# A fused vision block on eight cores: the order of a four-direction scan, and the last heads of an attention

## The chip, the cores and the metric

One Trainium2 chip, eight cores, one image of the batch per core; the cores exchange nothing. The metric is the device time in microseconds (us) of the slowest core. Engines: TensorE (PE, with PEld for its weight loads), VectorE (DVE), ScalarE (ACT), GpSimd (POOL), and SyncE, which issues the DMAs.

## The reference, cut to what matters

Four layers run one after the other on an image of 48 channels and 16 x 16 places: a windowed attention with an MLP, a convolution with an attention over all 256 places in 8 heads of 6 channels, a selective scan in four directions, and a hypercomplex mixing layer with an MLP. The change touches the second and the third.

```python
# layer 1, per head: 256 x 256 scores, softmax, weighing of v
attn = softmax(einsum('bhdn,bhdm->bhnm', q, k) * temperature)
out = einsum('bhnm,bhdm->bhdn', attn, v)
# layer 2: directions 0 (rows), 1 (columns), 2 and 3 (both reversed), 16 states per channel
dts, Bs, Cs = split(einsum('bkdl,kcd->bkcl', xs, x_proj_weight), [6, 22], axis=2)
delta = softplus(einsum('bkrl,kdr->bkdl', dts, dt_projs_weight) + bias)
def step(h, inp):
    u_t, d_t, B_t, C_t = inp
    h = exp(d_t[..., None] * A) * h + (d_t * u_t)[..., None] * B_t[:, :, None, :]
    return h, einsum('bkdn,bkn->bkd', h, C_t)
```

## The kernel before

All engines run streams written out by hand; the order in a stream is the order of the source, and semaphores (the table `S`) order the engines against each other. A core's image stands as two halves of 48 partitions, rows 0 to 47 (up) and 64 to 111 (down) of a tile.

**Second attention.** For each head `scores_less` (L726 issues its products) makes scores with the row maximum already taken off, ACT takes the exponential into `prob` (L1028), and `weigh` (L698) multiplies with v and adds up in one PSUM bank. The maxima come in pairs of heads: DVE reduces them (L1266), POOL splits each into two bf16 parts (L1430, L1432), PE transposes them into place (`less_maximum`, L711), and DVE or ACT copies the result to `q_less` (L1272, L1023). PE's order at the end is: weigh(0), scores of heads 4 and 5, weigh(1), transposes of heads 6 and 7, weigh(2), scores of 6 and 7, weigh(3) to weigh(7). Heads of even and odd number lie in the two halves of PE's rows.

**Scan.** The work is cut into 12 chunks (`NCHUNK`), 3 for each direction; a chunk holds 16 channels as 2 blocks (`CB`) of 8 channels x 16 states = 128 partitions with 256 steps each. For chunk n: PE replicates step sizes and inputs from channels to partitions into PSUM (`replicate`, L809: two products of 256 columns for the decays, two for the drives). The replicated value is a sum of two fp32r parts, the rounded value in one row half and the rest in the other, so one product over 112 rows adds them. ACT makes the decays by two exponentials (L1074), DVE multiplies the drive with B (`drive_in`, L1309) and runs the recurrence (`scan`, L1325), POOL multiplies the state with C (`weigh_states`, L442), and PE adds it to the output sum (`sum_states`, L816). The last chunk is scanned and weighed by DVE in two blocks (L1314, L438). Decays rotate over three PSUM banks, drives over two. Directions are taken one after the other, in the order 0, 1, 3, 2 (`TURN`). DVE makes drive n + 1 before scan n from chunk 3 on. B and C of a direction are replicated by PE (`replicate_bc`, L771) and copied out by ACT (L1046), those of the first direction's B by DVE. The rounding into two parts is done per direction: the high parts by ACT (L1061, L1063), POOL (L1459, L1466, L1468) or DVE, the low parts by POOL (L1448, L1454, L1461, L1464). Chunk 0 is replicated in fp32 without rounding (`replicate_first`, L789). `keep_clock` (L502) and `keep_clock_beside_y` (L837) are products with a zero tile that keep PE at work.

Of the kernel before, what the change touches and what calls it, by code (L numbers as in the profile page):

```python
# [28 lines left out]
SIDE = 16  # L29
# [79 lines left out]
def build(nc, drams, out):  # L109
    ctx = ExitStack()  # L110
    with ctx:
# [10 lines left out]
        def w(name, rows=slice(0, R), part=0, n=None):  # L122
# [88 lines left out]
        dl_hl = sb("dl_hl", [R, KDIR, TOK], F32R)  # L211
        du_hl = sb("du_hl", [R, KDIR, TOK], F32R)
# [30 lines left out]
            "dl_hi dl_lo_first dl_lo du_hi_first du_hi du_lo_first du_lo dl_rep du_rep dt_bias_set decay_set drive_set state_set weighed_set weighed_first last_weighed y_mm dl_hi_first dl_rep_first b_mm state_first decay_first signed_dve signed_pool "  # L243
# [14 lines left out]
        Y, DL_BANK, DU_BANK = 1, (2, 3, 6), (7, 0)  # L258
# [118 lines left out]
        TURN = (0, 1, 3, 2)  # L377

        def chunk(n):
            return TURN[n // NCB], n % NCB  # L380


        LAST = NCHUNK - 1

# [7 lines left out]
        def drive_block(i):  # L392

            return bank[DU_BANK[i]][:, i * TOK:(i + 1) * TOK]

        def restart_column(n):

            return TOK - (n // NCB >= 2)

        def moving_steps(d):  # L400

            return slice(1, TOK) if d < 2 else slice(0, TOK - 1)
# [22 lines left out]
        def copied_bc(engine_copy, turn, which):  # L425

            d = TURN[turn]
            if d % 2:
                dst = rep[:, d, which, :].rearrange("p (w s h) -> p s w h", s=2, w=SIDE)
                return engine_copy(dst, by_half(BC_BANK, which * HT).rearrange("p s (w h) -> p s w h", w=SIDE))  # L430
            return engine_copy(halves(rep[:, d, which, :]), by_half(BC_BANK, which * HT))
# [35 lines left out]

        def max_parts(g):
            return [numbers(0)[:, :, g * HG1:(g + 1) * HG1, i] for i in range(2)]

        def numbers(side):
# [6 lines left out]
            (dl_hl[32:64, :, :].bitcast(F32), 0.0), (du_hl[32:64, :, :].bitcast(F32), 0.0), (xn3[32:64, :, :], 0.0),  # L478
            (x_dup[32:64, :], 0.0), (dl_hl[:, 0:2, 0:1].bitcast(F32), 0.0), (dl_hl[:, 2:4, TOK - 1:TOK].bitcast(F32), 0.0))
# [18 lines left out]
        def _(pe):  # L498
# [203 lines left out]
            def less_maximum(g):  # L702

                pe.wait_ge(S["mx_mid"], g + 1)
                if g == 1:
                    pe.wait_ge(S["less_first"], 1)
                elif g:
                    pe.wait_ge(S["less_copied"], g - 1)
                for m in range(2):
                    at = (2 * g + m) * 64  # L710
                    mm = pe.transpose(bank[LESS][:, at:at + 64].bitcast(BF16), pair_block(m, 0, g), ident_b[:, :])  # L711
                mm.then_inc(S["less_mm"], 1)

            def scores_less(g):
# [5 lines left out]
                for h in range(g * HG1, (g + 1) * HG1):  # L720
# [40 lines left out]
            def replicate_bc(turn, parts=(0, 1)):  # L761
                d = TURN[turn]
                if turn == 1:
                    pe.wait_ge(S["b_first"], 1)
                    pe.wait_ge(S["c_first"], 1)
                elif turn:
                    pe.wait_ge(S["bc_copied"], turn - 1)
                for which in parts:
                    for half in range(2):
                        rows = half_rows[half]  # L770
                        mm = pe.matmul(bank[BC_BANK + half][:, which * HT:(which + 1) * HT],  # L771
                                       wrep[rows, (2 * half + which) * KDIR + d, :, :].rearrange("p a n -> p (a n)"), (xb, xbt)[d % 2][rows, :], start=True, stop=True)
                mm.then_inc(S["bc_mm" if 1 in parts else "b_mm"], 1)
# [9 lines left out]
            replicate_bc(0, (0,))  # L783
            keep_clock(1, 6)

            def replicate_first(which, i):

                src, to = ((delta, decay_block(0, i)), (du, drive_block(i)))[which]
                return pe.matmul(to, w("selr", half_rows[0], i, 128), src[half_rows[0], 0, :], start=True, stop=True)  # L789

            def replicate(n):

                d, q = chunk(n)
                for which in range(2):
                    if n == 1:
                        pe.wait_ge(S[("dl_lo_first", "du_lo_first")[which]], 1)
                    elif q == 0:
                        pe.wait_ge(S[("dl_lo", "du_lo")[which]], n // NCB)
                    if which:
                        pe.wait_ge(S["drive_set"], max(n, CB))  # L800
                    elif n == NDL - 1:
                        pe.wait_ge(S["state_first"], 1)
                    elif n >= NDL:
                        pe.wait_ge(S["state_set"], n - NDL + 1)
                    to = bank[DU_BANK[n % 2]] if which else decay_at(n)
                    steps_of = (dl_hl, du_hl)[which][:, d, :]
                    for i in range(CB):
                        e = q * CB + i
                        mm = pe.matmul(to[:, i * TOK:(i + 1) * TOK], selr[:, e * 128:(e + 1) * 128], column_major(steps_of) if d % 2 else steps_of, start=True, stop=True)  # L809
                    mm.then_inc(S[("dl_rep", "du_rep")[which]], 1)  # L810
# [19 lines left out]
            replicate_first(1, 0).then_inc(S["du_rep"], 1)  # L830
            replicate_first(1, 1).then_inc(S["du_rep"], 1)
            pe.wait_ge(S["delta_set"], 2)
            replicate_first(0, 1).then_inc(S["dl_rep"], 1)
# [5 lines left out]
            pe.wait_ge(S["selr_set"], 1)  # L839
            replicate(1)  # L840
            pe.wait_ge(S["b_first"], 1)
            replicate_bc(0, (1,))

            pe.wait_ge(S["skip_set"], 1)
            for z in range(2):
# [4 lines left out]
            replicate(2)  # L850
            keep_clock_beside_y()
            replicate_bc(1)
            for n in range(1, LAST):
                if n + 2 < NCHUNK:
                    replicate(n + 2)
                    keep_clock_beside_y()
                if n in (3, 6):
                    replicate_bc(n // 3 + 1)
                if n >= 2:
                    sum_states(n - 2)  # L860
# [68 lines left out]
        def _(act):  # L929
# [118 lines left out]
            def copy_bc(turn):  # L1048

                act.wait_ge(S["bc_mm"], turn + 1)  # L1050
                if TURN[turn] % 2:
                    copied_bc(act_copy, turn, 1)
                    copied_bc(act_copy, turn, 0).then_inc(S["bc_copied"], 1)
# [11 lines left out]
            def decays(n):  # L1065
                d, q = chunk(n)
                if n:
                    act.wait_ge(S["dl_rep"], n + 1)
# [623 lines left out]
```

## Time and profile before

| | us |
|---|---|
| median of 3 runs (lowest, highest) | 93.92 (93.91, 93.98) |
| the profiled execution | 94.03 |
| its span, slowest core (all cores) | 92.2 (91.4 to 92.2) |
| second attention, scores to last weigh | 39.2 to 47.4 |
| scan, first drive to first half scan of the last chunk | 53.37 to 73.37 |
| scan, last weighed block of VectorE ends | 75.5 |

Over the span PE is busy for 90%, DVE 66%, ACT 61%, POOL 44%; the granted clock of TensorE is 1.000 on every core and in all 40 slices, which is its upper level of 2.4 GHz. Times in the views are us from the first instruction of core 0, the slowest; the 1.8 us between the span and the execution's time lie outside it. A timeline row merges equal instructions that follow each other; the start of the next row less its own start is what the group took in the stream.

### The profile page before, as it was taken

The page shows a single profiled execution, that of the slowest core. Times are in us where ns is not written, and L with a number is a line of the kernel's source. Part 1 is how long each engine was busy: PE and PEld are TensorE (multiplying, and loading weights), DVE is VectorE, ACT ScalarE, POOL GpSimd, SP SyncE. Part 2 cuts the span into 40 slices and gives each one's busy share as a digit, 9 for nine tenths or more (in the row PEclk, how much of TensorE's full clock was granted, in tenths as well). Part 3 has the DMA queues.
Part 4 walks back from the last instruction along what each step waited for, and adds up shares of the span by engine and source line. Part 5 has one row for each costly group of instructions (what it writes and reads, how often), then busy time and mean ns, then how long its engine had stood idle before and what let it go on. Part 6 is the DMA issues. An engine that isn't in the chain of part 4 may idle for free.

```text
span 92.2 us, 1901 instructions; the slowest of 8 cores (91.4 to 92.2 us)
## 1 busy us (share of the span) xinstructions
PE 83.3 (90%) x680; PEld 52.4 (57%) x680; DVE 60.9 (66%) x176; ACT 56.5 (61%) x134; POOL 40.6 (44%) x67
## 2 busy tenths in 40 slices
PE   5999899998999998889998999998989997989880
PEld 2447232785568596325773778675757543477560
DVE  0043999997873667697107489999999974393611
ACT  5152854897679485839653986958285704473770
POOL 6992089910000120033000788989999950063000
PEclk9999999999999999999999999999999999999999
DMA  1899999000000000000000000000000000000000
GB/s 47 79 312 284 274 337 324 22 0 4 0 0 0 0 0 0 7 0 0 0 7 0 0 0 4 0 0 7 0 0 4 0 0 0 7 0 0 0 0 25
DMA packets 1127, 4.02 MB, mean 44 GB/s; under 512 B 247, under 2 KB 471, under 8 KB 1118
## 3 DMA queue, kind: packets, MB, share of 16 engines
q1 hardware_dynamic: 1118, 3.90, 15.1%
q8 instruction: 5, 0.08, 0.4%
q14 instruction: 4, 0.03, 0.1%
HBM read 3.85 MB, written 0.06 MB: 42 GB/s over the span
## 4 chain that ended last, share of the span: by engine, by line
PE 38%; DVE 26%; POOL 12%; ACT 10%; issue 6%; DMA 5%; SPq 1%; POOLq 0%; DVEq 0%
PE psum L502 5%; DMA in_qk<-w_qk 5%; PE psum L698 4%; DVE state L1325 4%; DVE nmx L1266 4%; POOL weighed L442 3%; PE psum L816 3%; ACT keep L965 3%; DVE dropped L1170 3%; PE psum L266 2%; PE psum L907 2%; DVE top_a L1165 2%; POOL weighed L438 2%; POOL du_hl L1454 2%; POOL dl_hl L1448 2%
## 5 line engine op out<-in xcount | busy, mean ns | idle before, releaser
L502 PE MATMUL psum<-idle 128*128 128x512 bf16 x74 | 23.6, 412 | 1.5 <-DVE idle L1117 1.0
L442 POOL TENSOR_TENSOR weighed<-state,rep 128x512 f32<-128x512 f32 x10 | 12.5, 1274 | 0.2
L1325 DVE TENSOR_TENSOR_SCAN state<-psum,drive 128x512 f32<-128x512 f32 x10 | 12.2, 1215 | 0.2
L1074 ACT ACTIVATE psum<-psum,a_col 128x256 f32<-128x256 f32 (+1 forms) x24 | 9.7, 448 | 2.6 <-PE psum L809 2.3
L502 PEld LDWEIGHTS psum<-idle 128*128 128x128 bf16 x74 | 6.9, 105 | 7.8 <-issue 2.6
L816 PE MATMUL psum<-weighed,in_scan 128*64 128x128 f32 x96 | 8.2, 288 | 1.3 <-POOL weighed L442 1.1
L816 PEld LDWEIGHTS psum<-weighed,in_scan 128*64 128x64 f32 x96 | 5.0, 135 | 4.3 <-POOL weighed L442 2.6
L1309 DVE TENSOR_TENSOR drive<-psum,rep 128x512 f32<-128x512 f32 x11 | 7.2, 666 | 0.0
L1421 POOL TENSOR_SCALAR xp<-scaled,halved,in_conv 48x128 f32<-48x128 f32 x2 | 1.0, 477 | 13.2 <-DVE scaled L294 13.1
L288 DVE TENSOR_TENSOR unit<-psum,root 112x128 f32<-112x128 f32 x6 | 1.8, 292 | 6.6 <-ACT root L274 6.6
L809 PE MATMUL psum<-dl_hl,selr 112*128 112x256 f32 x22 | 5.6, 339 | 0.0
L272 ACT ACTIVATE sq<-psum 112x128 f32<-112x128 f32 x4 | 1.1, 278 | 6.9 <-PE psum L816 2.9
L1266 DVE TENSOR_REDUCE nmx<-psum 128x4 f32<-128x1024 f32 (+1 forms) x5 | 4.9, 1004 | 0.7 <-PE psum L687 0.7
L1028 ACT ACTIVATE prob<-psum 128x512 f32<-128x512 f32 x8 | 4.5, 596 | 1.3 <-PE psum L726 1.1
L1430 POOL CAST wide<-nmx 128x4 bf16<-128x4 f32 x4 | 0.8, 201 | 8.8 <-DVE nmx L1266 8.8
L809 PE MATMUL psum<-du_hl,selr 112*128 112x256 f32 x22 | 4.5, 286 | 0.0
L274 ACT ACTIVATE root<-psum,in_norm 112x128 f32<-112x128 f32 x6 | 2.2, 368 | 3.6 <-PE psum L266 3.6
L698 PE MATMUL psum<-prob,v 128*64 128x128 f32 x64 | 4.4, 279 | 0.0
L809 PEld LDWEIGHTS psum<-dl_hl,selr 112*128 112x128 f32 x22 | 3.4, 189 | 1.7 <-issue 1.4
L1046 ACT ACTIVATE rep<-psum 128x256 f32<-128x256 f32 (+1 forms) x6 | 2.3, 417 | 3.0 <-PE psum L771 3.0
L1438 POOL COPY x_dup<-xb 48x128 f32<-48x128 f32 x2 | 0.8, 386 | 6.8 <-DVE xb L1288 6.8
L698 PEld LDWEIGHTS psum<-prob,v 128*64 128x64 f32 x64 | 3.4, 136 | 0.6 <-issue 0.4
(240 smaller groups left out, 193.3 us busy)
## 6 DMA issues: line engine op xcount, KB each, us to landing
in_window<-w_window SPq DMA_DIRECT2D x1, 921.5 KB, 7.6
in_scan<-w_scan SPq DMA_DIRECT2D x1, 894.5 KB, 11.3
in_mix<-w_mix SPq DMA_DIRECT2D x1, 794.0 KB, 12.9
in_conv<-w_conv SPq DMA_DIRECT2D x1, 688.5 KB, 9.3
in_qk<-w_qk SPq DMA_DIRECT2D x1, 267.5 KB, 4.7
in_first<-w_first SPq DMA_DIRECT2D x1, 105.0 KB, 2.3
out<-o_sb SPq DMA_DIRECT2D x1, 56.0 KB, 1.6
in_norm<-w_norm SPq DMA_DIRECT2D x1, 52.5 KB, 3.0
```

Source lines behind the costliest of these rows:

```text
L442: return engine.tensor_tensor(weighed[:, n % NB, :, :], state[:, n % NB, :, :], c.unsqueeze(1).to_broadcast([128, CB, TOK]), ALU.mult)
L502: pe.matmul(bank[free][:, 0:quarters * 128], idle[:, :], idle[:, :].unsqueeze(1).to_broadcast([128, quarters, 128]), start=True, stop=True)
L698: mm = pe.matmul(bank[AV1][n * HB:(n + 1) * HB, 0:HT], v1[:, m, h * HB:(h + 1) * HB], prob1[:, h % NPROB, m, n * HT:(n + 1) * HT], start=h ...
L809: mm = pe.matmul(to[:, i * TOK:(i + 1) * TOK], selr[:, e * 128:(e + 1) * 128], column_major(steps_of) if d % 2 else steps_of, start=True, ...
L816: mm = pe.matmul(y_of_parity(z, d % 2), w("selc", all_rows, q * CB + i, HB), of_parity(weighed[:, n % NB, i, :], z, d % 2), start=False, s ...
L965: act.activation(keep[:, t, h, :], bank[5 + t][:, h * WT:(h + 1) * WT], ACT.Relu, scale=-1.0, bias=top_b[:, t, h, 7:8]).then_inc(S["below_ ...
L1028: act.activation(prob1[:, h % NPROB, :, :].rearrange("p m n -> p (m n)"), bank[S2_BANK[h % NS2]][:, :], ACT.Exp).then_inc(S["exp1"], 1)
L1074: a = act.activation(decay_block(n, i)[:, part], decay_block(n, i)[:, part], ACT.Exp, scale=a_col[:, e:e + 1])
L1170: op = dve.match_replace(out=dropped[:, t, h, :], in_to_replace=top_a[:, t, h, :], in_values=sc[t][:, h, :], imm_value=-3e38)
L1266: return dve.tensor_reduce(nmx1[:, :, first:first + count].rearrange("p n h -> p h n"), psum[:, first * 512:(first + count) * 512].rearran ...
L1309: dve.tensor_tensor(drive[:, n % NB, :, :], bank[DU_BANK[n % 2]][:, :].rearrange("p (i n) -> p i n", i=CB), rep[:, d, 0, :].unsqueeze(1).t ...
L1325: dve.tensor_tensor_scan(flat[0], decay_at(n)[:, 0:CB * TOK][:, ::way], flat[1], 0.0, ALU.mult, ALU.add).then_inc(S["state_set"], 1)
```

## The change

Scan: `TURN` becomes pairs of directions, ((0, 1), (3, 2)), and the 12 chunks alternate between the two directions of a pair. The low and high parts of a rounding stand in two layers of a tile instead of in the two row halves, so one instruction over 112 rows rounds both directions of a pair. The replication of one chunk now takes its 48 rows only: for each of decay and drive of a pair of chunks there are eight products of 48 rows, alternating between the upper and the lower rows (high and low part, added up in PSUM), where there were four of 112 rows. PE does them for both chunks at once. DVE's order is drive n, drive n + 1, scan n, scan n + 1. All B, C replications are issued before pair 2. `POOL_DRIVES` is empty, so every branch that asks for it is dead and DVE makes all drives. PE waits for both softplus results before the first replication, and one more B is replicated ahead of it.

Attention: heads 6 and 7 form groups of their own (`LESS_HEADS`).

```diff
-        TURN = (0, 1, 3, 2)
+        TURN = ((0, 1), (3, 2))
+        NPAIR = NCHUNK // 2
         def chunk(n):
-            return TURN[n // NCB], n % NCB
+            pair, second = n // 2, n % 2
+            return TURN[pair // NCB][second], pair % NCB
+        POOL_DRIVES = ()
+        LESS_HEADS = ((0, 2), (2, 4), (4, 6), (6, 7), (7, 8))
...
             scores_less(2)
+            less_maximum(3)
             weigh(1)
-            less_maximum(3)
             weigh(2)
+            less_maximum(4)
             scores_less(3)
-            for h in range(3, H1):
+            weigh(3)
+            scores_less(4)
+            for h in range(4, H1):
                 weigh(h)
...
-            replicate_bc(0, (0,))
+            replicate_bc(0, 0).then_inc(S["b_mm"], 1)
+            replicate_bc(1, 0).then_inc(S["b_mm"], 1)
             keep_clock(1, 6)
...
+            def replicate_pair(pair, which):
+                phase, q = pair // NCB, pair % NCB
+                for i in range(CB):
+                    e = q * CB + i
+                    for low in range(2):
+                        for n in (2 * pair, 2 * pair + 1):
+                            d, _ = chunk(n)
+                            rows = half_rows[d % 2]
+                            mm = pe.matmul((decay_at, drive_at)[which](n)[:, i * TOK:(i + 1) * TOK], selr[rows, e * 128:(e + 1) * 128],
+                                           in_order(d, (dl_hl, du_hl)[which][rows, low, phase, :]), start=low == 0, stop=low == 1)
+                return mm
+            def replicate_decays(pair):
+                pe.wait_ge(S["state_set"], 2 * pair + 1 - NDL + 1)
+            def replicate_drives(pair):
+                pe.wait_ge(*drive_free(2 * pair - 2))
+                pe.wait_ge(*drive_free(2 * pair - 1))
...
-            pe.wait_ge(S["delta_set"], 1)
+            pe.wait_ge(S["delta_set"], 2)
             replicate_first(0, 0).then_inc(S["dl_rep_first"], 1)
...
+            replicate_decays(1)
+            replicate_drives(1)
...
+            for pair in range(2, NPAIR):
+                replicate_drives(pair)
+                keep_clock_beside_y()
+                replicate_decays(pair)
+                keep_clock_beside_y()
+                sum_states(2 * pair - 4)
+                sum_states(2 * pair - 3)
...
             for i in range(CB):
-                dve.wait_ge(S["du_rep"], i + 1)
-                dve.tensor_tensor(drive[:, 0, i, :], drive_block(i), rep[:, 0, 0, :], ALU.mult).then_inc(S["drive_set"], 1)
-            for i in range(CB):
+                dve.wait_ge(S["du_rep_first"], i + 1)
+                dve.tensor_tensor(drive[:, 0, i, :], drive_block(0, i), rep[:, 0, 0, :], ALU.mult).then_inc(S["drive_set"], 1)
                 scan_block(0, i, 1).then_inc(S[("state_first", "state_set")[i]], 1)
-            for n in (1, 2):
-                drive_in(n)
+            drive_in(dve, 1).then_inc(S["drive_set"], 1)
+            scan_block(1, 0, 1).then_inc(S["state_first"], 1)
+            scan_block(1, 1, 1).then_inc(S["state_set"], 1)
+            for n in range(2, NCHUNK, 2):
+                for k in (n, n + 1):
+                    if k not in POOL_DRIVES:
+                        drive_next(k)
                 scan(n)
-            drive_in(3)
-            for n in range(3, LAST):
-                drive_in(n + 1)
-                scan(n)
+                if n + 1 < LAST:
+                    scan(n + 1)
...
+            def lower_bits(phase):
+                pool.tensor_tensor(dl_hl[:, 1, phase, steps], delta[:, phase, steps], dl_hl[:, 0, phase, steps].bitcast(F32), ALU.subtract).then_inc(S["dl_lo"], 1)
+                pool.tensor_tensor(du_hl[:, 1, phase, :], du[:, phase, :], du_hl[:, 0, phase, :].bitcast(F32), ALU.subtract).then_inc(S["du_lo"], 1)
```

## Rows read from the trace of the kernel before

**Rows 1.** Stretches: busy time of each engine (with its instructions), granted clock.

```profile
59.07:66.50 7.43, 6.97 (x68) 5.15 (x65) 7.43 (x10) 4.53 (x13) 7.04 (x8) 1.00 0.01 2
```

**Rows 2.** What VectorE waited for from 53 to 76 us: in total, times, longest.

```profile
DVE drive L1330 <- PE psum L789: 0.6, 1, 0.6
```

**Rows 3.** Timeline of PE, end of the second attention: start, length, group, idle before.

```profile
42.30 0.66 PE L698 MATMUL psum<-prob,v 128*64 128x128 f32 x8
42.89 0.40 PE L726 MATMUL psum<-q_less,qk_st 64*128 64x256 bf16 x4
43.22 0.66 PE L698 MATMUL psum<-prob,v 128*64 128x128 f32 x8
43.92 0.29 PE L711 MATMUL psum<-ident_b,wide 128*128 128x128 bf16 x2
44.13 0.66 PE L698 MATMUL psum<-prob,v 128*64 128x128 f32 x8
44.73 0.40 PE L726 MATMUL psum<-q_less,qk_st 64*128 64x256 bf16 x4
45.05 2.40 PE L698 MATMUL psum<-prob,v 128*64 128x128 f32 x40
47.39 0.39 PE L502 MATMUL psum<-idle 128*128 128x512 bf16 x1
```

**Rows 4.** Timeline of ACT in the same stretch.

```profile
45.15 1.26 ACT L1028 ACTIVATE prob<-psum 128x512 f32<-128x512 f32 x2 [0.57 <-PE psum L726]
```

**Rows 5.** Timeline of PE at the entry of the scan.

```profile
51.39 0.49 PE L771 MATMUL psum<-xb,wrep 48*128 48x128 f32 x4
51.82 0.39 PE L502 MATMUL psum<-idle 128*128 128x512 bf16 x1
52.13 0.70 PE L789 MATMUL psum<-delta,in_scan 48*128 48x256 f32 x2
52.67 1.02 PE L789 MATMUL psum<-du,in_scan 48*128 48x256 f32 x4
53.53 0.59 PE L789 MATMUL psum<-delta,in_scan 48*128 48x256 f32 x2
```

**Rows 6.** Timeline of PE inside the scan.

```profile
59.49 0.51 PE L809 MATMUL psum<-dl_hl,selr 112*128 112x256 f32 x2
...
60.14 0.34 PE L837 MATMUL psum<-idle 128*128 128x384 bf16 x1
60.41 0.71 PE L771 MATMUL psum<-xbt,wrep 48*128 48x128 f32 x8
61.06 0.68 PE L816 MATMUL psum<-weighed,in_scan 128*64 128x128 f32 x8
61.67 0.51 PE L809 MATMUL psum<-dl_hl,selr 112*128 112x256 f32 x2
```

**Rows 7.** Timeline of VectorE (DVE) in the scan.

```profile
53.37 0.79 DVE L1330 TENSOR_TENSOR drive<-psum,rep 128x256 f32<-128x256 f32 x2 [0.62 <-PE psum L789]
54.07 1.26 DVE L1314 TENSOR_TENSOR_SCAN state<-psum,drive 128x256 f32<-128x256 f32 x2
55.25 0.67 DVE L1309 TENSOR_TENSOR drive<-psum,rep 128x512 f32<-128x512 f32 x1
56.02 1.22 DVE L1325 TENSOR_TENSOR_SCAN state<-psum,drive 128x512 f32<-128x512 f32 x1
...
61.38 0.67 DVE L1309 TENSOR_TENSOR drive<-psum,rep 128x512 f32<-128x512 f32 x1
61.96 1.21 DVE L1325 TENSOR_TENSOR_SCAN state<-psum,drive 128x512 f32<-128x512 f32 x1
63.09 0.67 DVE L1309 TENSOR_TENSOR drive<-psum,rep 128x512 f32<-128x512 f32 x1
```

**Rows 8.** Groups of ACT from 53 to 73.3 us: busy, mean ns.

```profile
L1074 ACT ACTIVATE psum<-psum,a_col 128x256 f32<-128x256 f32 (+1 forms) x24 | 9.7, 448 | 2.6 <-PE psum L809 2.3 <-PE psum L789 0.3
```

**Rows 9.** Groups of POOL from 50 to 76 us: busy, mean ns, idle before.

```profile
L1448 POOL TENSOR_TENSOR dl_hl<-delta,dl_hl 48x255 fp32r<-48x255 f32 x3 | 2.2, 721 | 0.2
```

More of the change, by code:

```diff
@@ L719, in scores_less @@
                     pe.wait_ge(S["less_first"], 1)
-                for h in range(g * HG1, (g + 1) * HG1):
+                for h in range(*LESS_HEADS[g]):
                     if h < NS2:
@@ L759, in step_sizes, with replicate_bc @@
                 mm.then_inc(S["z_mm"], 1)
[L761 to L773, printed above, removed]
+            def replicate_bc(d, which):
+                for half in range(2):
+                    rows = half_rows[half]
+                    mm = pe.matmul(bank[BC_BANK + half][:, bc_at(d, which):bc_at(d, which) + HT],
+                                   wrep[rows, (2 * half + which) * KDIR + d, :, :].rearrange("p a n -> p (a n)"), (xb, xbt)[d % 2][rows, :], start=True, stop=True)
+                return mm
             keep_clock(2, 6)
@@ L782, in _, with in_order @@
             pe.wait_ge(S["wrep_set"], 1)
-            replicate_bc(0, (0,))
+            replicate_bc(0, 0).then_inc(S["b_mm"], 1)
+            replicate_bc(1, 0).then_inc(S["b_mm"], 1)
             keep_clock(1, 6)
+            def in_order(d, ap):
+                return column_major(ap) if d % 2 else ap
             def replicate_first(which, i):
-                src, to = ((delta, decay_block(0, i)), (du, drive_block(i)))[which]
-                return pe.matmul(to, w("selr", half_rows[0], i, 128), src[half_rows[0], 0, :], start=True, stop=True)
@@ L791, in replicate @@
[L791 to L806, printed above, removed]
-                    for i in range(CB):
-                        e = q * CB + i
-                        mm = pe.matmul(to[:, i * TOK:(i + 1) * TOK], selr[:, e * 128:(e + 1) * 128], column_major(steps_of) if d % 2 else steps_of, start=True, stop=True)
-                    mm.then_inc(S[("dl_rep", "du_rep")[which]], 1)
+                for n in range(2):
+                    d, _ = chunk(n)
+                    src, to = ((delta, decay_block), (du, drive_block))[which]
+                    mm = pe.matmul(to(n, i), w("selr", half_rows[d % 2], i, 128), in_order(d, src[half_rows[d % 2], 0, :]), start=True, stop=True)
@@ L1055, in copy_bc @@
                     both = psum[:, BC_BANK * 512:(BC_BANK + 2) * 512].rearrange("p (s x) -> p s x", s=2)[:, :, 0:TOK]
[L1056 to L1063 removed]
+                    act_copy(rep[:, d, :, :].rearrange("p w (s n) -> p w s n", s=2), both.rearrange("p s (w n) -> p w s n", w=2)).then_inc(S["bc_copied"], 1)
@@ L1082, in _ @@
             act.wait_ge(S["a_neg"], 1)
-            for n in range(NCHUNK):
-                decays(n)
-                if n == 1:
-                    act.wait_ge(S["bc_mm"], 1)
-                    copied_bc(act_copy, 0, 1).then_inc(S["c_first"], 1)
-                if n in (3, 5):
-                    upper_bits(TURN[{3: 2, 5: 3}[n]])
-                elif n in (2, 4, 7):
-                    copy_bc(n // 3 + 1)
+            decays(0)
+            decays(1)
+            act.wait_ge(S["bc_mm"], 2)
+            for d in TURN[0]:
+                copied_bc(act_copy, d, 1).then_inc(S["c_first"], 1)
+            decays(2)
+            copy_drive(3)
+            decays(3)
+            act.activation(dl_hl[:, 0, 1, moving_steps(1)], delta[:, 1, moving_steps(1)], ACT.Copy).then_inc(S["dl_hi"], 1)
+            act.wait_ge(S["du_set"], 2)
+            act.activation(du_hl[:, 0, 1, :], du[:, 1, :], ACT.Copy).then_inc(S["du_hi"], 1)
+            act.wait_ge(S["bc_mm"], KDIR)
+            copy_bc(TURN[1][0])
+            decays(4)
+            decays(5)
+            copy_bc(TURN[1][1])
+            for n in range(6, NCHUNK):
+                if n % 2 == 0:
+                    copy_drive(n + 1)
+                decays(n)
             act.preload_act_table(ACT.Abs_reciprocal_sqrt)
@@ L1276, in _ @@
             copy_less(1)
-            maxima(H1 - 2, 1)
+            maxima(H1 - 2, 1).then_inc(S["s1_max"], 1)
             copy_less(2)
@@ L1424, in _ @@
             pool.wait_ge(S["spread_mm"], HP1)
-            for g in range(HP1):
-                mine = nmx1[:, :, g * HG1:(g + 1) * HG1]
+            for g, of in enumerate(LESS_HEADS):
+                mine = nmx1[:, :, slice(*of)]
                 pool.wait_ge(S["s1_max"], g + 1)
```

232 lines of the change are left out of this document (127 added, 105 removed).

## The prediction, made before the changed kernel had run

> **What bounds the kernel now.** I read the windows first. Inside the scan VectorE is busy for all of the 7.43 us of a stretch; PE has 0.46 us without work there, GpSimd 0.39, ScalarE 2.90 [rows 1]. The waits come next: from 53 to 76 us VectorE waits once, 0.62 us for the first replicated drive (L789), and never again [rows 2]. So from 53.37 on the time is VectorE's own instructions laid end to end, and PE, ScalarE and GpSimd, full as two of them are, sit beside it. The scan starts when that first drive is there, and that hangs on PE's queue [rows 5]. The third place is the end of the second attention. There the timeline of PE is without a gap, except that the transposes of heads 6 and 7 begin 0.11 us late: weigh(1) starts at 43.22 and a weigh takes 0.59, so it is over by 43.81, and they start at 43.92 [rows 3]. The exponentials of heads 6 and 7 start at 45.15 and are through 1.26 us later, at 46.41 [rows 4]; the last weigh begins about 0.44 before 47.39, at 46.95. PE, not ScalarE, sets the end. Three places, three terms.
>
> **Term 1, the attention: +0.41 us.** Costs in PE's stream, by differences of starts [rows 3]: a weigh that follows something else 0.59 (42.30 to 42.89); scores of two heads 0.33 and 0.32 (42.89 to 43.22, 44.73 to 45.05); transposes 0.21 (43.92 to 44.13); five weighs in a row 2.34 (45.05 to 47.39), so one that follows a weigh (2.34 - 0.59) / 4 = 0.44. From 42.30 to 47.39 the kernel before takes 5.09. The new order is weigh(0) 0.59, scores of 4 and 5 0.33, transposes 0.21, weigh(1) and weigh(2) 0.59 + 0.44, transposes 0.21, scores of head 6, weigh(3) 0.59, scores of head 7, weigh(4) to weigh(7) 0.59 + 3 x 0.44 = 1.91. What do the scores of one head cost? The two heads of a pair lie in different row halves and four products of 256 columns start and end within 0.32, where one row half alone would need at least two after each other; no row shows a single head. Its ends are 0.21, which is what the short transposes take, and 0.33; I take 0.32, since the two products of a head share their rows and can't go side by side. Sum 0.59 + 0.33 + 0.21 + 1.03 + 0.21 + 0.32 + 0.59 + 0.32 + 1.91 = 5.51, less 5.09 gives 0.42; rounding of the parts leaves 0.41 to 0.42. With 0.21 a head it is 0.20. Below nothing it can't be: the one idle stretch that could vanish, 0.11, is in the sum. What the split brings, an earlier score of head 6, lands on ScalarE, whose last exponential ends about half a microsecond before it is needed (46.41 against 46.95), and even a later one would be covered: head 7's scores come about 0.9 later than head 6's, and weigh(7) later too. GpSimd and VectorE take one more small round of maxima each; both are early by more than their 0.2 to 0.3 us instructions, as the transposes now wait behind a weigh.
>
> The Trainium skill says that changing the tiling mode, other than going from tile to tile, drains TensorE (TensorEngine Tiling (Array Packing), Key Properties). The rows agree in size: a weigh costs 0.59 after another kind of product and 0.44 after its own. By that rule single heads pay twice for each change into the half-row form and back, which speaks against the split; a sum that left the changes out would take 0.15 less for each new group, and come to about +0.1.
>
> **Term 2, the entry of the scan: +0.22.** PE now replicates the second B ahead of the first step sizes. Four instructions of L771 take 51.39 to 51.82 = 0.43 [rows 5], eight take 60.41 to 61.06 = 0.65 [rows 6], so four more cost 0.22, all of it ahead of the clock keeper at 51.82 and of the first replication at 52.13. Waiting for the second softplus (the second delta) costs nothing if it is done by 52.13 + 0.22 = 52.35; ScalarE starts the next table load right behind it, at 52.15. The replications themselves are eight products instead of four, but an upper and a lower one go side by side: in L771 two more products of 128 columns, one of each half, cost the 0.22 just found, and one product of L789 with 256 columns costs (53.53 - 52.67) / 2 = 0.43 alone [rows 5], that is 0.215 for 128. So two cost what one does. The first drive moves from 53.37 to 53.59. VectorE's extra copy of B (about 0.4 us in place of a rounding of 0.27) fits into its wait of 0.62 [rows 2]. Ends: 0 (the clock keeper gives way) and 0.43 (a second product that is not hidden).
>
> **Term 3, VectorE's own order: +0.24.** By [rows 7]: two half drives 0.70 (53.37 to 54.07), two half scans 1.18 (54.07 to 55.25), a drive directly ahead of its own scan 0.77 (55.25 to 56.02), otherwise a drive 0.58 (61.38 to 61.96) and a scan 1.13 (61.96 to 63.09). So a scan that has its own drive right ahead of it waits 0.19. Before, up to the last chunk: 0.70 + 1.18, chunks 1 and 2 at 0.77 + 1.13 each, then nine drives and eight scans, 5.22 + 9.04; together 19.94 (the trace has 20.00). After: chunk 0 in turns, 2 x (0.35 + 0.19) + 1.18 = 2.26; chunk 1 0.77 + 1.18 = 1.95; then ten drives 5.80 and nine scans 10.17. Together 20.18, or 0.24 more: three such waits in place of two, and 0.05 for a scan cut in two. That a half drive's wait is 0.19 too is the value of the whole one; ends are 0 and 0.2 each, so the term lies between -0.14 and 0.27. The instructions behind it (last chunk, the two weighed blocks) don't change.
>
> **What lies beside it and costs nothing.** From pair 2 on VectorE takes 2 x (0.58 + 1.13) = 3.42 us for a pair. PE has in the same time eight side-by-side steps for drives and decays at the 0.65 that a chunk's four products took (59.49 to 60.14) [rows 6], twice, so 1.3; two clock keepers 0.54; two sums at 0.61 each, 1.22; and some 0.3 for the changes of form. Together about 3.4 at the highest, 3.0 with products packed as closely as L771's. It waits for drive n + 1 and then for the end of scan n (1.2 later), after which it needs 0.65 for the decays, and ScalarE 0.81 for the two exponentials of the chunk (0.45 the last, [rows 8]): 1.2 + 0.65 + 0.1 + 0.85 = 2.8 of the 3.4 that VectorE leaves. The thinnest place is pair 1: PE may start its decays when chunk 0 is scanned, about 55.9; decays, clock keeper and drives take 0.65 + 0.27 + 0.65 and 0.2 to land, 57.6 to 57.7, and VectorE asks for the drive at 57.77. If PE packs worse, VectorE waits here by 0.1 to 0.4. GpSimd loses work, eleven casts and subtractions becoming six: at L1448's 0.72 [rows 9] at most 3.6 us, about 3.3 as some are the shorter casts; it was not waited for. ScalarE gives up two casts.
>
> **Sum.** 0.41 + 0.22 + 0.24 = 0.87 on the profiled execution's 94.03 gives 94.90. That execution stands 0.11 over the median of 93.92; I take it off: 94.79, say 94.8. With all ends low it would be 94.0, with all high and 0.4 for pair 1 95.5; as they won't all fall together, the forecast's own range is 94.2 to 95.4.
>
> **Rivals.** *PE becomes the bound.* If products of fp32r in the two row halves do not go side by side (no row shows this kind, only fp32), eight of them at 0.65 / 4 = 0.16 cost 1.3 for decays and again for drives, and a pair takes 1.3 + 1.3 + 0.54 + 1.22 = 4.36 against 3.42. Four pairs lose 3.8, pair 1 and the entry some 1.2 more: 94.8 + 5 = 99.8. It decides once a pair costs PE over 3.42. The Trainium skill holds that small-K products in distinct row groups run at once and that one alone takes what a full one takes (TensorE: Matmul & The Clock Gate, Why this matters for your kernels); L771 agrees, and by that rule the rival falls.
>
> *PE late by a little.* The packing works but the changes of form eat the slack of 0 to 0.4 us a pair; 0.2 for each of five pairs is 1.0: 95.8. For it speaks that every pair has four changes where the chunks before had one; against it that PE's waits in the new order are for VectorE itself.
>
> *Faster.* GpSimd has about 3.3 us less to do beside VectorE. All rows of VectorE's drives and scans were taken with GpSimd at work for 7.04 of 7.43 us [rows 1], so the trace does not say how long they are without it. If VectorE gets back half of each microsecond in which GpSimd is still, that is 1.65, and the time 93.1; it decides from a quarter on (0.87 / 3.3). Against it: a scan beside GpSimd's roundings took 1.22 (56.02), one beside its weighing 1.21 (61.96), and the drives 0.67 [rows 7], though these load GpSimd differently. The Trainium skill says that a VectorE instruction with one SBUF input does not contend with GpSimd (SBUF — State Buffer, Who interferes with whom); the drives and scans are such, as PSUM is the other source.
>
> *No change.* Terms 1 and 2 at their low ends and term 3 at its own: 94.0.
>
> **Chances.** Forecast 0.62, PE a little late 0.11, PE the bound 0.06, no change 0.08, faster 0.13. A measurement of this kernel tells 0.2%, or 0.19 us, from nothing. So faster 0.13, same 0.08, slower 0.79. The range may leave out 0.2: from 93.9, which leaves out the faster cases, to 96.0, which leaves out PE as the bound.
>
> **What would show it.** After: from weigh(0) to the end of the last weigh 5.5 us, with ScalarE's last exponential ending before PE asks; the first drive 0.2 later relative to L771's first row; VectorE still without waits, and 20.2 us (20.0 before) from the first drive to the first half scan of the last chunk. A VectorE wait for drives or decays in every pair would show the late PE; replications that start one after the other, 0.11 or more apart instead of in twos, the bound PE; drives under 0.66 or scans under 1.21 us the faster case.

## The result, and the profile after

The changed kernel is slower by 0.95%: ratio 1.0095 (95% interval 1.0079 to 1.0111). On the 93.95 us of the kernel before this is 0.89 us, 94.84. The forecast was 94.8 with a range of 93.9 to 96.0.

Executions in which a core ran late are left out of every ratio (two kernels had too few others for an interval), and core 2 of the profiled execution of after, its slowest, is such a core: it starts weigh(0) at 43.60, where [rows 3] have 42.30, ahead of the changed stages. So I compare stages by their lengths, not by the span. They agree from core to core within 0.02 us, the last row within 0.04:

| stage, us (median of 8 cores) | before | after |
|---|---|---|
| weigh(0) to the end of the last weigh (attention) | 5.09 | 5.51 |
| from there to the first replication of B | 4.00 | 4.00 |
| first replication of B to the first drive (entry) | 1.98 | 2.22 |
| first drive to the first half scan of the last chunk (scan) | 20.00 | 20.26 |
| rest of the span | 18.88 | 18.87 |

The changed stages add 0.42 + 0.24 + 0.26 = 0.92 us. The other two stay.

PE at the end of the attention, after, timeline (start, length, group, idle before); it answers [rows 3]:

```profile
43.60 0.66 PE L735 MATMUL psum<-prob,v 128*64 128x128 f32 x8
44.19 0.40 PE L763 MATMUL psum<-q_less,qk_st 64*128 64x256 bf16 x4
44.52 0.28 PE L748 MATMUL psum<-ident_b,wide 128*128 128x128 bf16 x2
44.73 1.09 PE L735 MATMUL psum<-prob,v 128*64 128x128 f32 x16
45.76 0.29 PE L748 MATMUL psum<-ident_b,wide 128*128 128x128 bf16 x2
45.98 0.39 PE L763 MATMUL psum<-q_less,qk_st 64*128 64x256 bf16 x2
46.29 0.66 PE L735 MATMUL psum<-prob,v 128*64 128x128 f32 x8
46.88 0.39 PE L763 MATMUL psum<-q_less,qk_st 64*128 64x256 bf16 x2
47.20 1.97 PE L735 MATMUL psum<-prob,v 128*64 128x128 f32 x32
49.10 0.60 PE L539 MATMUL psum<-idle 128*128 128x512 bf16 x2
```

The 0.11 us by which the transposes were late before is gone: weigh(1) and weigh(2) start at 44.73, take 0.59 + 0.44 = 1.03, and the transposes start at 45.76. The scores of a single head take 46.29 - 45.98 = 0.31 and 47.20 - 46.88 = 0.32, as long as those of two heads did (44.52 - 44.19 = 0.33). ScalarE, which answers [rows 4]:

```profile
46.40 0.60 ACT L1079 ACTIVATE prob<-psum 128x512 f32<-128x512 f32 x1 [0.31 <-PE psum L763]
47.31 0.60 ACT L1079 ACTIVATE prob<-psum 128x512 f32<-128x512 f32 x1 [0.31 <-PE psum L763]
```

The last exponential ends at 47.91, and PE asks for it about 0.44 before 49.10, at 48.66. PE sets the end, as before.

PE at the entry, after, which answers [rows 5]:

```profile
53.11 0.49 PE L804 MATMUL psum<-xb,wrep 48*128 48x128 f32 x4
53.43 0.39 PE L804 MATMUL psum<-xbt,wrep 48*128 48x128 f32 x4
53.75 0.39 PE L539 MATMUL psum<-idle 128*128 128x512 bf16 x1
54.07 0.70 PE L828 MATMUL psum<-delta,in_scan 48*128 48x256 f32 x4
54.61 1.03 PE L828 MATMUL psum<-du,in_scan 48*128 48x256 f32 x8
55.47 0.60 PE L828 MATMUL psum<-delta,in_scan 48*128 48x256 f32 x4
```

The second B stands at 53.43; from the first B to the clock keeper it is 0.64 in place of 0.43. Everything up to 54.61 then keeps its distances, 0.32 (0.31 before) and 0.54. Eight instructions of L828 on the drives take 0.86, as four of L789 did; the first drive then starts 0.72 behind the first of them (55.33 - 54.61), 0.70 before. So of the 0.24 the second B's place in the queue is 0.21.

VectorE in the scan, after, which answers [rows 7], and its waits:

```profile
55.33 0.42 DVE L1393 TENSOR_TENSOR drive<-psum,rep 128x256 f32<-128x256 f32 x1 [0.70 <-PE psum L828]
55.85 0.69 DVE L1376 TENSOR_TENSOR_SCAN state<-psum,drive 128x256 f32<-128x256 f32 x1
56.46 0.40 DVE L1393 TENSOR_TENSOR drive<-psum,rep 128x256 f32<-128x256 f32 x1
56.96 0.69 DVE L1376 TENSOR_TENSOR_SCAN state<-psum,drive 128x256 f32<-128x256 f32 x1
57.57 0.67 DVE L458 TENSOR_TENSOR drive<-psum,rep 128x512 f32<-128x512 f32 x1
58.34 1.27 DVE L1376 TENSOR_TENSOR_SCAN state<-psum,drive 128x256 f32<-128x256 f32 x2
59.55 1.29 DVE L458 TENSOR_TENSOR drive<-psum,rep 128x512 f32<-128x512 f32 x2
60.76 2.33 DVE L1387 TENSOR_TENSOR_SCAN state<-psum,drive 128x512 f32<-128x512 f32 x2
63.00 1.26 DVE L458 TENSOR_TENSOR drive<-psum,rep 128x512 f32<-128x512 f32 x2
...
66.43 1.26 DVE L458 TENSOR_TENSOR drive<-psum,rep 128x512 f32<-128x512 f32 x2
...
75.59 0.67 DVE L1376 TENSOR_TENSOR_SCAN state<-psum,drive 128x256 f32<-128x256 f32 x1
```

```profile
DVE drive L1393 <- PE psum L828: 0.7, 1, 0.7
```

One wait again, for the first drive. A half drive directly ahead of its own scan takes 0.52 and 0.50, where a half drive took 0.35. Pair 1 takes 3.45 (59.55 to 63.00); the later pairs repeat in 3.42 to 3.43.

PE and GpSimd inside the scan, after; these rows answer [rows 6]:

```profile
58.75 0.76 PE L840 MATMUL psum<-du_hl,selr 48*128 48x256 f32 x8
...
60.99 0.76 PE L840 MATMUL psum<-du_hl,selr 48*128 48x256 f32 x8 [0.32 <-DVE drive L458]
61.67 0.34 PE L881 MATMUL psum<-idle 128*128 128x384 bf16 x1
...
62.99 1.12 PE L861 MATMUL psum<-weighed,in_scan 128*64 128x128 f32 x16
64.41 0.38 PE L840 MATMUL psum<-du_hl,selr 48*128 48x256 f32 x2 [0.30 <-DVE drive L458]
```

```profile
68.90 2.51 POOL L469 TENSOR_TENSOR weighed<-state,rep 128x512 f32<-128x512 f32 x2 [0.92 <-DVE state L1387]
```

(In the last row of PE the view ends behind two of the eight products.) Eight products take 61.67 - 60.99 = 0.68, where the four of [rows 6] took 0.65, and they start in twos, at most 0.04 apart: the row halves work side by side. The 0.65 was at the upper end of the kernel before, where other chunks' four took from 0.59 (61.67 to 62.26), so eight cost up to 0.1 more than four. PE waits for VectorE's drive before each pair (0.30 us here). GpSimd rests 0.92 us of each late pair; it had next to no rest before.

### The profile page after: what moved, and what is told of

Same layout as the page of the kernel before. It is cut to its first block and busy times, and to the rows that moved or that the text cites. A ratio compares the mean times of both kernels' runs of the same rounds, so it can differ in the third digit from the quotient of the medians.

```text
span 94.5 us, 1989 instructions; the slowest of 8 cores (92.4 to 94.5 us)
## 1 busy us (share of the span) xinstructions
PE 84.6 (90%) x726; PEld 53.4 (56%) x726; DVE 61.6 (65%) x178; ACT 55.3 (59%) x131; POOL 35.9 (38%) x62
## 5 line engine op out<-in xcount | busy, mean ns | idle before, releaser
L539 PE MATMUL psum<-idle 128*128 128x512 bf16 x74 | 24.1, 419 | 1.4 <-DVE idle L1181 1.0
L1387 DVE TENSOR_TENSOR_SCAN state<-psum,drive 128x512 f32<-128x512 f32 x9 | 10.5, 1206 | 0.0
L861 PE MATMUL psum<-weighed,in_scan 128*64 128x128 f32 x96 | 7.2, 283 | 0.4 <-POOL weighed L465 0.3
L840 PE MATMUL psum<-du_hl,selr 48*128 48x256 f32 x40 | 3.7, 303 | 1.1 <-DVE drive L458 1.1
L1501 POOL CAST wide<-nmx 128x4 bf16<-128x4 f32 (+1 forms) x5 | 1.0, 198 | 8.7 <-DVE nmx L1330 7.8
L1376 DVE TENSOR_TENSOR_SCAN state<-psum,drive 128x256 f32<-128x256 f32 x6 | 4.0, 681 | 0.3
L840 PE MATMUL psum<-dl_hl,selr 48*128 48x256 f32 x40 | 3.8, 304 | 0.3
L840 PEld LDWEIGHTS psum<-du_hl,selr 48*128 48x128 f32 x40 | 2.8, 185 | 2.1 <-issue 1.1
L881 PE MATMUL psum<-idle 128*128 128x384 bf16 x11 | 3.7, 336 | 0.0
```

The costliest lines, as they stand in the source:

```text
L539: pe.matmul(bank[free][:, 0:quarters * 128], idle[:, :], idle[:, :].unsqueeze(1).to_broadcast([128, quarters, 128]), start=True, stop=True)
L840: mm = pe.matmul((decay_at, drive_at)[which](n)[:, i * TOK:(i + 1) * TOK], selr[rows, e * 128:(e + 1) * 128], in_order(d, (dl_hl, du_hl)[w ...
L861: mm = pe.matmul(y_of_parity(z, d % 2), w("selc", all_rows, q * CB + i, HB), of_parity(weighed[:, n % NB, i, :], z, d % 2), start=False, s ...
L881: pe.matmul(bank[Y][:, HT:512], idle[:, :], idle[:, :].unsqueeze(1).to_broadcast([128, 3, 128]), start=False, stop=False)
L1376: return dve.tensor_tensor_scan(state[:, n % NB, i, ::way], decay_block(n, i)[:, ::way], drive[:, n % NB, i, ::way], 0.0, ALU.mult, ALU.add)
L1387: dve.tensor_tensor_scan(flat[0], decay_at(n)[:, 0:CB * TOK][:, ::way], flat[1], 0.0, ALU.mult, ALU.add).then_inc(S["state_set"], 1)
```

## The experiments

Every ratio is to the kernel before. Because one chip's executions scatter by some tenths of a per cent, the verdicts on mechanisms rest on the stages (attention, entry, scan), medians of eight cores.

| kernel | attention | entry | scan | sum | ratio (95%) |
|---|---|---|---|---|---|
| before | 5.09 | 1.98 | 20.00 | 27.07 | 1 |
| after | 5.51 | 2.22 | 20.26 | 27.99 | 1.0095 (1.0079 to 1.0111) |
| heads alone | 5.50 | 1.98 | 20.00 | 27.48 | 1.0027 (0.9980 to 1.0073) |
| scan alone | 5.09 | 2.22 | 20.26 | 27.57 | 1.0047 (1.0004 to 1.0090) |
| late second B | 5.50 | 2.04 | 20.26 | 27.80 | 1.0052 (1.0007 to 1.0097) |
| drives ahead | 5.50 | 2.22 | 20.50 | 28.22 | no interval; 95.19 and 95.24 us |
| drives ahead, PE's drives first | 5.50 | 2.22 | 19.60 | 27.32 | no interval; 94.11 and 94.23 us |
| all three costs out | 5.09 | 2.04 | 19.91 | 27.04 | 0.9998 (0.9977 to 1.0020) |
| after, drives 7 and 9 on GpSimd | 5.51 | 2.22 | 20.26 | 27.99 | 1.0093 (1.0075 to 1.0111) |
| costs out, drive 7 on GpSimd | 5.09 | 2.04 | 19.76 | 26.89 | 0.9973 (0.9951 to 0.9995) |
| costs out, drive 1 between half scans | 5.09 | 2.04 | 19.75 | 26.88 | 0.9980 (0.9955 to 1.0005) |
| the same, drive 9 on GpSimd | 5.09 | 2.04 | 19.32 | 26.45 | 0.9958 (0.9920 to 0.9996) |

### The attention alone, and the scan alone

The first is the kernel before with the part of the diff that says `LESS_HEADS`, the second the changed kernel without it.

> The kernel before with the attention part alone (heads 6 and 7 as groups of their own, one more pair of transposes, two single scores). Theory (three terms add up): +0.41 us on 93.93, 94.34, ratio 1.0044; from weigh(0) to the end of the last weigh 5.50 us in place of 5.09. Rival (the whole loss lies in the scan and the attention's own is covered by what follows): 1.000. Second rival (the split helps once the scan is left alone): below 0.998.

> The changed kernel with the attention as it was. Theory: the scan's two terms remain, 0.24 + 0.26 = 0.50 us, so 94.4 and a ratio of 1.0053 to the kernel before. Rival (the loss is the attention's, the pairs cost nothing): 1.000 to 1.001. Rival (the scan costs it all): 1.0095.

Measured: the attention 5.50 and no other stage moved; the scan's stages 2.22 and 20.26 with the attention back at 5.09. The parts add up, 0.41 + 0.50 = 0.91, to the whole 0.92. The ratio of the first run can't tell its 0.4% from nothing; the stage lengths of all eight cores can.

### The entry: a late second B

```diff
             replicate_bc(0, 0).then_inc(S["b_mm"], 1)
-            replicate_bc(1, 0).then_inc(S["b_mm"], 1)
             keep_clock(1, 6)
...
             replicate_first(1, 1).then_inc(S["du_rep_first"], 1)
+            pe.wait_ge(S["b_first"], 1)
+            replicate_bc(1, 0).then_inc(S["b_mm"], 1)
             replicate_first(0, 1).then_inc(S["dl_rep_first"], 1)
...
+                        act.wait_ge(S["b_mm"], 2)
+                        act.wait_ge(S["b_first"], 1)
+                        copied_bc(act_copy, 1, 0).then_inc(S["b_first"], 1)
...
-            dve.wait_ge(S["b_mm"], 2)
-            for d in TURN[0]:
-                copied_bc(dve.tensor_copy, d, 0).then_inc(S["b_first"], 1)
+            dve.wait_ge(S["b_mm"], 1)
+            copied_bc(dve.tensor_copy, 0, 0).then_inc(S["b_first"], 1)
```

> The changed kernel with the second direction's B replicated behind the first drives on PE and copied by ScalarE beside the first decays, so that the first replications wait for one B only, as before. Theory (the extra B in PE's queue is the price of the entry): the first drive 0.22 earlier, 94.6, ratio to before 1.0071, 0.22 below the changed kernel. Rival (the wait for the second softplus sets the entry): no gain, 1.0095. Rival (the copy on ScalarE delays the decays of chunk 0): first drive earlier, but the scan waits, 1.008 to 1.0095.

PE of this kernel on core 0:

```profile
51.43 0.49 PE L804 MATMUL psum<-xb,wrep 48*128 48x128 f32 x4
51.86 0.39 PE L539 MATMUL psum<-idle 128*128 128x512 bf16 x1
52.22 0.70 PE L827 MATMUL psum<-delta,in_scan 48*128 48x256 f32 x4
```

From the first B to the clock keeper it is 0.43 again, but from the clock keeper to the first replication 0.36, where it was 0.31 before and 0.32 after: ScalarE ends the second softplus (L1095) at 52.17 and PE starts at 52.22, so the wait for it shows here by 0.04. In the changed kernel it ends at 53.85 and PE starts at 54.07, 0.22 behind. The entry is 2.04, so 0.18 of the 0.24 came back, not 0.22; 0.06 stays: 0.04 for the wait, 0.02 for the eight products in place of four. The theory holds in place and misses in size. The scan stayed at 20.26, so ScalarE's copy delayed nothing here.

### VectorE's order, and what queues behind it

```diff
             for i in range(CB):
                 dve.wait_ge(S["du_rep_first"], i + 1)
                 dve.tensor_tensor(drive[:, 0, i, :], drive_block(0, i), rep[:, 0, 0, :], ALU.mult).then_inc(S["drive_set"], 1)
+            dve.wait_ge(S["b_first"], 2)
+            drive_in(dve, 1).then_inc(S["drive_set"], 1)
+            for i in range(CB):
                 dve.wait_ge(S[("decay_first", "decay_set")[i]], 1)
                 dve.wait_ge(S["drive_set"], i + 1)
                 scan_block(0, i, 1).then_inc(S[("state_first", "state_set")[i]], 1)
-            dve.wait_ge(S["b_first"], 2)
-            drive_in(dve, 1).then_inc(S["drive_set"], 1)
             dve.wait_ge(S["decay_set"], 2)
             dve.wait_ge(*drive_done(1))
-            scan_block(1, 0, 1).then_inc(S["state_first"], 1)
-            scan_block(1, 1, 1).then_inc(S["state_set"], 1)
+            scan(1)
```

> The changed kernel with VectorE's opening in another order: both half drives and the drive of chunk 1 first, then the scans of chunks 0 and 1, the second whole; no scan stands right behind its own drive. By VectorE's own instructions 0.63 us less up to the drive of chunk 2 (4.22 becomes 0.70 + 0.58 + 1.18 + 1.13 = 3.59). But chunk 0 is scanned 0.2 us later, PE may start the decays of pair 1 only then, and the drives of pair 1 stand behind them: they would land at about 0.6 us after VectorE asks. Theory (the thinnest place is pair 1): the gain is eaten by a wait for the drives of pair 1, time within 0.2 us of the changed kernel, ratio to before 1.008 to 1.011, and VectorE shows a wait of 0.4 to 0.8 us. Rival (VectorE's own instructions alone set the scan): 94.2, ratio 1.003, no wait.

VectorE of this kernel, timeline and waits, and PE beside it:

```profile
54.10 0.79 DVE L1393 TENSOR_TENSOR drive<-psum,rep 128x256 f32<-128x256 f32 x2 [0.70 <-PE psum L828]
...
56.58 1.20 DVE L1387 TENSOR_TENSOR_SCAN state<-psum,drive 128x512 f32<-128x512 f32 x1
58.56 1.29 DVE L458 TENSOR_TENSOR drive<-psum,rep 128x512 f32<-128x512 f32 x2 [0.78 <-PE psum L840]
```

```profile
DVE drive L458 <- PE psum L840: 0.8, 1, 0.8
```

```profile
56.81 0.76 PE L840 MATMUL psum<-dl_hl,selr 48*128 48x256 f32 x8 [0.86 <-DVE state L1376]
...
57.76 0.76 PE L840 MATMUL psum<-du_hl,selr 48*128 48x256 f32 x8
```

VectorE's own work up to the drive of chunk 2 shrank as reckoned: 56.58 + 1.13 - 54.10 = 3.61 in place of 4.22. But PE stood idle for 0.86 us until chunk 0 was scanned, replicated the decays, and only then the drives (57.76); VectorE waited 0.8 us for them. The scan became 0.24 longer than the changed kernel's. Here, where VectorE waits, its drive starts 0.80 behind the first of PE's products for it (58.56 - 57.76); in the changed kernel it is 0.80 too (59.55 - 58.75). So the changed kernel has no slack at pair 1: its drives start at the very time they land.

The next kernel has the same order and, in PE's queue, the drives of pair 1 first:

```diff
+            replicate_drives(1)
+            keep_clock_beside_y()
             replicate_decays(1)
-            keep_clock_beside_y()
-            replicate_drives(1)
```

> As the run with VectorE's drives ahead, and PE replicates the drives of pair 1 before its decays, so they no longer wait for the scan of chunk 0. Theory (only that queue order ate the gain): from the first drive to the first half scan of the last chunk 20.26 - 0.63 = 19.63 us, no wait of VectorE, 0.6 under the changed kernel, ratio to before 1.003. Rival (the decays of pair 1, now behind the drives, are late in turn): VectorE waits 0.2 or more for ScalarE, 19.9 or more, ratio 1.006 to 1.010.

The scan took 19.60, 0.66 less than the changed kernel's 20.26. The waits behind their own drives and the cut scan are real and can be avoided; with this the scan of the pairs is 0.40 shorter than that of the kernel before. But that kernel has two such waits of 0.19 itself [rows 7], 0.38 of the 0.40, and no run takes them out there: that the pairs gain anything of their own is not shown.

### All costs out

The two edits of this kind, the late second B, and the attention as before, together.

> The pairs of directions kept, and all three costs taken out: heads 6 and 7 as one group again, the late second B, VectorE's drives ahead with PE's drives first. Theory (the pairs themselves cost nothing and the three costs are all there is): stages 5.09 + 2.04 + 19.63 against 5.09 + 1.98 + 20.00 before, 0.31 below the kernel before: 93.6, ratio 0.9967. Rival (the pairing has a cost of its own that the three terms hide): 1.000 or above.

VectorE waits in it, beside the wait for the first drive:

```profile
DVE drive L458 <- ACT rep L1085: 0.2, 1, 0.2
```

The expected 0.31 did not come: 27.04 against 27.07. The late B and the early drive of chunk 1 collide. ScalarE copies B between two decays, and VectorE now wants it 0.70 us behind the start of its first drive, where it was 2.24 in the changed kernel. It waits 0.2 for it, and the drive of chunk 1 starts 0.99 behind the first one (54.84 - 53.85) in place of 0.70. The late B gained 0.18 at the entry and cost 0.31 in the scan (19.60 to 19.91). With the drive of chunk 1 moved between the two half scans of chunk 0 that wait goes:

> As the run with all three costs out, but the drive of chunk 1 stands between the two half scans of chunk 0, where the second B is there without a wait. Theory (the 0.31 that run lost against its sum are VectorE's 0.21 wait for ScalarE's copy of the second B and the 0.1 of a gap around it): 19.6 us from the first drive to the last chunk, stages 5.09 + 2.05 + 19.6 = 26.74 against 27.07 before, 93.6, ratio 0.9965. Rival (another wait takes its place, for the drives of pair 1 or the decays of chunk 1): 19.8 or more, 0.998 to 1.000.

The scan took 19.75, which is half of what was missing. The next thing late is the decay of chunk 2, from ScalarE, and ScalarE had waited 1.30 for PE's products:

```profile
58.29 1.26 DVE L458 TENSOR_TENSOR drive<-psum,rep 128x512 f32<-128x512 f32 x2
59.62 2.34 DVE L1376 TENSOR_TENSOR_SCAN state<-psum,drive 128x512 f32<-128x512 f32 x2
```

```profile
57.98 0.76 PE L826 MATMUL psum<-dl_hl,selr 48*128 48x256 f32 x8
```

```profile
58.77 1.54 ACT L1115 ACTIVATE psum<-psum,a_col 128x256 f32<-128x256 f32 x4 [1.30 <-PE psum L826]
```

The scan follows its two drives after 1.33, where 1.18 is the rule: ScalarE's first two exponentials, 0.37 and 0.45 from 58.77, end at 59.59, and the scan starts at 59.62. PE starts the products of these decays 3.28 behind VectorE's first drive (57.98 - 54.70), where it was 2.73 with the early second B (56.48 - 53.75 in the kernel with PE's drives first): the late B stands in PE's queue ahead of them, and PE's replication of C waits for its copy. So both waits come from the late B. The rival, another wait in its place, was right for 0.15.

### GpSimd making some drives

The changed kernel has the code for it; only the list changes: `POOL_DRIVES = (7, 9)`.

> The changed kernel with the drives of chunks 7 and 9 made by GpSimd from a copy that ScalarE takes out of PSUM, in place of VectorE. Theory (VectorE is the bound, GpSimd has the room that its timeline shows): two drives at 0.58 are gone, 1.16, but GpSimd needs about 1.3 for each and has only some 3.0 - 1.2 us idle from pair 3 on, so it gets late by 0.7 and the gain is about 0.5: 94.3, ratio 1.004. Rival (all of it gained): 93.7, 0.998. Rival (GpSimd's lateness reaches the end whole, through the weighing of the last chunks): slower than the changed kernel, 1.012 or more.

The scan took 20.26, to a hundredth the same as with all drives on VectorE. VectorE's timeline and waits and GpSimd's timeline say why:

```profile
64.90 0.66 DVE L458 TENSOR_TENSOR drive<-psum,rep 128x512 f32<-128x512 f32 x1
65.66 2.34 DVE L1387 TENSOR_TENSOR_SCAN state<-psum,drive 128x512 f32<-128x512 f32 x2
...
68.66 1.22 DVE L1387 TENSOR_TENSOR_SCAN state<-psum,drive 128x512 f32<-128x512 f32 x1
70.62 1.23 DVE L1387 TENSOR_TENSOR_SCAN state<-psum,drive 128x512 f32<-128x512 f32 x1 [0.73 <-POOL drive L458]
```

```profile
DVE state L1387 <- POOL drive L458: 0.7, 1, 0.7
```

```profile
66.66 2.52 POOL L469 TENSOR_TENSOR weighed<-state,rep 128x512 f32<-128x512 f32 x2
69.26 1.27 POOL L458 TENSOR_TENSOR drive<-drive,rep 128x512 f32<-128x512 f32 x1
```

Each drive that left VectorE took its cover with it: the drive of chunk 6 now stands directly ahead of its own scan, at 65.66 - 64.90 = 0.76 in place of 0.58, and so does that of chunk 8. Two drives less save 1.16, these gaps give back 0.36, and the wait for GpSimd's drive of chunk 9 the rest (0.7 by the view, 70.62 - 68.66 - 1.13 = 0.83 by the starts): GpSimd could start it only at 69.26, behind two weighings, and needs 1.27. Neither theory nor rivals had the gaps. So "VectorE making all drives" costs nothing against this list, and the list gains nothing.

With the costs out and only chunk 7 on GpSimd:

> The pairs with all three costs out and the drive of chunk 7 alone made by GpSimd. Theory: one drive less on VectorE, 0.58, with 1.3 us of GpSimd's idle time used: 19.05 us from the first drive to the last chunk, 93.0, ratio 0.991. Rival (ScalarE's copy or GpSimd comes too late for the scan of chunk 7): VectorE waits for the drive by 0.3 or more, ratio 0.994 or more.

0.15 came of the 0.58 in the scan (19.91 to 19.76): the gap ahead of scan 6 took 0.17 of the rest (a drive of 0.75 in place of 0.58), and the wait of scan 7 for GpSimd's drive 0.26 (it starts 1.39 behind scan 6, in place of 1.13), as the rival had it. Last, a drive of GpSimd that has neither: chunk 9, the drive of chunk 8 ahead of scan 7, on the better opening.

```diff
+        POOL_DRIVES = (9,)
...
-                    if k not in POOL_DRIVES:
+                    if k not in POOL_DRIVES and not (k == n and n + 1 in POOL_DRIVES):
                         drive_next(k)
                 scan(n)
+                if n + 3 in POOL_DRIVES:
+                    drive_next(n + 2)
                 if n + 1 < LAST:
                     scan(n + 1)
```

> The same, with the drive of chunk 9 made by GpSimd and that of chunk 8 moved ahead of scan 7, so that no scan stands behind its own drive. Theory: one drive less on VectorE without a wait of its own, 19.6 - 0.58 = 19.0, stages 26.15 against 27.07, 93.05, ratio 0.990. Rival (GpSimd, already behind, delivers the drive late as it did for chunk 7 in one core, or ends later with the weighing of chunk 10): 19.2 or more, or a rest of the span longer than 18.9; ratio 0.993 or more.

19.32, that is 0.43 of 0.58: the rival's number. Three scans in a row took 3.51 (67.95 to 71.46) where three times 1.13 are 3.39, so the scan of chunk 9 still waited 0.12 for its drive, which GpSimd ended at 70.17:

```profile
67.95 3.60 DVE L1376 TENSOR_TENSOR_SCAN state<-psum,drive 128x512 f32<-128x512 f32 x3
71.46 1.26 DVE L458 TENSOR_TENSOR drive<-psum,rep 128x512 f32<-128x512 f32 x2
```

```profile
68.89 1.28 POOL L458 TENSOR_TENSOR drive<-drive,rep 128x512 f32<-128x512 f32 x1
```

This kernel is faster than the one before, with a ratio of 0.9958 (0.9920 to 0.9996) and 0.62 us less by its stages; by its stages it is 1.54 under the changed kernel. The same moves on VectorE and GpSimd were not tried on the kernel before, so how much of this the pairs are needed for stays open.

## Why the prediction came out

*What bounds.* VectorE without a recorded wait from the first drive, PE at the entry and at the end of the attention: the same three places bound the kernel after.

*Term 1, 0.41, measured 0.42.* The choice of 0.32 for the scores of one head, which no row of before showed, was right (0.31 and 0.32), and ScalarE had 0.75 us to spare. A sum that left the changes of form out, +0.1, is ruled out. The alone-run shows the term in no other place.

*Term 2, 0.22, measured 0.24.* The place was right. The extra B took 0.21 of PE's queue, and the eight products 0.02 more than four, which the prediction had at nothing. The step "waiting for the second softplus costs nothing" was right by 0.22 us, and only behind the extra B: with the B moved away 0.04 of a wait showed, so moving it is worth 0.18. The copy of the second B on VectorE did fit into its wait.

*Term 3, 0.24, measured 0.26.* A half drive ahead of its own scan costs 0.35 + 0.15 to 0.17, where 0.19 was taken from the whole drive; chunk 0 took 2.24 (2.26 forecast), chunk 1 1.98 (1.95, as its user starts only when PE's drives land), and the drives of chunks 2 and 3 1.21 where 1.16 was reckoned. Small misses of both signs, and that those of chunks 0 and 1 cancel is luck.

*What costs nothing.* Eight of PE's products took 0.68, where 0.65 was reckoned, two sums 1.12 (62.99 to 64.41 less 0.30 idle) where 1.22 was reckoned, and PE idles before each pair. The thin place at pair 1 was named with a slack of 0.1 and had none; the run with the drives ahead showed it by a wait of 0.8. GpSimd's lighter load brought nothing.

*Rivals.* PE as the bound fell with the 0.68, against 0.65 in [rows 6]. With it stands the rule of the Trainium skill (TensorE: Matmul & The Clock Gate, Why this matters for your kernels) that small-K products in distinct row groups run at once; before there was a row for fp32 alone, now there is one for fp32r. PE a little late fell with VectorE's single wait. The faster rival said that VectorE gets time back where GpSimd is still: GpSimd now rests 0.92 of each late pair and VectorE's pair takes 3.42 to 3.43, which is the 3.42 of [rows 7]. Inside a late pair the first scan has GpSimd at work beside it for 31% of its time and is recorded at 1.21, as before; the second has it for 87% and is recorded at 1.20. So the sign named for the faster case, scans under 1.21, appears where GpSimd is busy, and the idle time is not its cause. This agrees with the Trainium skill (SBUF — State Buffer, Who interferes with whom), by which an instruction of VectorE with one SBUF input does not contend with GpSimd. No change fell with the interval. What was not tested is why a product of another form costs more after a change of form; the sums use its measured size alone.

*Later expectations that missed.* Five of the experiments were expected to gain more than they did: by 0.28 us (all costs out), 0.5 (drives 7 and 9 on GpSimd), 0.7 (drive 7), 0.15 (drive 1 between half scans) and 0.3 (drive 9). Each expectation took away one thing that VectorE did or waited for and did not look up what would be late next: ScalarE's copy of B, PE's products for the decay of chunk 2, the gap behind a drive that has lost its neighbour, and GpSimd's queue.

## What to carry to other kernels

These are drawn from this kernel alone. Where one in-order engine is busy without a gap, price a new order by its own rows: how long an instruction takes with something else between it and its user, and how long directly ahead of its user. Work that moves to a second engine is worth its time less the gap it leaves; move a neighbour into that gap first. Splitting a group to hand its first half over sooner costs the queue's fixed part again, and pays only if the receiver was what set the end.

## What the runs showed of the hardware that was not expected

The scores of one head (two products of 256 columns in one row half) take 0.31 to 0.32 us between their neighbours, as long as those of two heads in both halves, 0.33. Eight fp32r products of 48 rows, alternating between the row halves, take 0.66 to 0.70, and four of 112 rows took 0.59 to 0.66. A VectorE instruction that reads what the one right before it wrote starts later than otherwise, by 0.15 to 0.17 with 256 columns and by 0.17 to 0.19 with 512. VectorE's drives and scans keep their length, 0.67 and 1.20 to 1.21, whether GpSimd works beside a scan for 31% of its time or for all of it.
